# A transformer layer on one core: the order of out-projections, gate sums and row normalisation in the gate stage

## The edit

Four things change. Out-projection 3 gets a bank of its own (`banks[7]`), so that 2 and 3 stand behind each other on TensorE, and the inverse sums of batch 3 are spread ahead of the transposes of batch 0. The gate's column sums are computed ahead of the self attention's scores, into `pv`, and VectorE copies them out early. The transposes of the last three batches stand behind both out-projections, the last one behind the logits of batch 0, and the fillers between the logits go. The rows are normalised on ScalarE instead of VectorE (GpSimd computes the shift), VectorE's statistics of batches 2 and 3 stand behind the residual of batch 3, and all low parts of the normalised rows are taken on GpSimd.

```diff
-        gate_total = ps[:, 0, B * E:B * E + E]
+        gate_total = pv[:, 0:E]
...
+        OUT_BANKS = [5, 5, 5, 7]
...
# GpSimd
+            def rows_lo(b):
+                pool.wait_ge(norm_hi_ok, b + 1)
+                g.tensor_tensor(norm_lo[:, b], norm[:, b], norm_hi[:, b], ALU.subtract).then_inc(norm_lo_ok, 1)
...
-            inverse_roots(2)
-
-            pool.wait_ge(g_ok, 1)
-            for b in range(2):
-                pool.wait_ge(norm_hi_ok, b + 1)
-                g.tensor_tensor(norm_lo[:, b], norm[:, b], norm_hi[:, b], ALU.subtract).then_inc(norm_lo_ok, 1)
+            shifts(2)
+            for b in range(B):
+                rows_lo(b)
# ScalarE
-            gate_transposed(0)
-            attended_hi(3)
-            gate_transposed(1)
-            gate_transposed(2)
+            def normed_rows(b):
+                act.wait_ge(shift_ok, B + b + 1)
+                a.activation(norm[:, b], x_s[:, b], ACT.Identity, bias=shift[:, b:b + 1], scale=rstd[:, b:b + 1]).then_inc(normed[4], 1)
...
+            normed_rows(0)
+            gate_transposed(0)
+            attended_hi(3)
+            normed_rows(1)
+            gate_transposed(1)
+            gate_transposed(2)
             act.wait_ge(o2_mm, B)
-            for b in range(B - 1):
-                rows_hi(b)
+            rows_hi(0)
             gate_transposed(3)
-            rows_hi(B - 1)
+            rows_hi(1)
+            normed_rows(2)
+            normed_rows(3)
             act.wait_ge(g_sub, 1)
             a.activation(gsm[:, 2], gsm[:, 1], ACT.Exp).then_inc(g_exp, 1)
+            for b in range(2, B):
+                rows_hi(b)
             split_first(1, o2_mm)
# VectorE
-                link(v.tensor_tensor(norm[:, b], pv[:], bo_b[:], ALU.add))
+                link(v.tensor_tensor(norm[:, b], banks[OUT_BANKS[b]], bo_b[:], ALU.add))
...
+            def gate_statistics(b):
                 dve.wait_ge(resid_ok, b + 1)
-                statistics(b)
+                statistics(b, True)
...
+            dve.wait_ge(gate_mm, 1)
+            v.tensor_copy(gate_sum[:], gate_total).then_inc(gate_sum_ok, 1)
...
-            normed_batch(4, 0)
+            gate_statistics(0)
             self_bias(1)
             normalise(3)
             self_residual(1)
             attended_lo(3)
-            normed_batch(4, 1)
+            gate_statistics(1)
             self_bias(2)
             self_residual(2)
-            normed_batch(4, 2)
             self_bias(3)
             self_residual(3)
...
+            gate_statistics(2)
+            gate_statistics(3)
...
-            rows_lo(2)
             dve.wait_ge(g_mm, B - 1)
-            link(v.tensor_scalar(gate_sum[:], gate_total, -1.0, None, ALU.mult))
+            dve.wait_ge(gate_sum_ok, 1)
             for b in range(B - 1):
                 centred_logits(b)
-            normed_batch(4, 3)
-            rows_lo(3)
             link(centred_logits(B - 1))
+            dve.wait_ge(rstd_ok, 3 * B)
# TensorE
+                if b == 0:
+                    pe.wait_ge(gate_sum_ok, 1)
                 pe.wait_ge(tr_lo_ok[3], b + 1)
                 pe.wait_ge(att_lo_ok, 7)
-                if b:
+                if b in (1, 2):
                     pe.wait_ge(o2_out, b)
-                project(1, b, pv[:], o2_mm)
+                if b == B - 1:
+                    pe.wait_ge(ot_ok, B - 1)
+                project(1, b, banks[OUT_BANKS[b]], o2_mm)
...
+            pe.wait_ge(q2_act, 2)
+            gate_columns()
             scores2(0)
...
             out_project(1)
+            spread_inverse(3)
             turn_gate(0)
-            spread_inverse(3)
             out_project(2)
-            gate_columns()
+            out_project(3)
+            turn_gate(1)
+            turn_gate(2)
             gate_project(0)
-            turn_gate(1)
-            out_project(3)
+            turn_gate(3)
             gate_project(1)
-            turn_gate(2)
+            gate_project(2)
+            gate_project(3)
             pe.wait_ge(hi_ok, 1)
-            keep_busy(2)
-            gate_project(2)
-            keep_busy(2)
-            turn_gate(3)
-            keep_busy(2)
-            gate_project(3)
-            keep_busy(5)
+            pe.wait_ge(ot_ok, B)
+            keep_busy(5, 4)
             pe.wait_ge(g_ok, 1)
             nc.tensor.transpose(pv[0:B * E, 0:T], gsm[:, 3], ident[:]).then_inc(pt_g, 1)
-            keep_busy(13)
+            keep_busy(13, 7)
             pe.wait_ge(slot_ok, 1)
             nc.tensor.transpose(pk[:, 0:B * E], chosen[:, 2], ident[0:B * E, 0:B * E]).then_inc(slot_mm, 1)
-            keep_busy(3)
+            keep_busy(3, 7)
...
-                    pe.wait_ge(norm_lo_dve if pair else norm_lo_ok, 2)
+                    pe.wait_ge(norm_lo_ok, 2 * pair + 2)
```

More of the change, by code:

```diff
@@ L196, in decoder_layer @@
         q2_mm = sem("q2_mm"); k2_mm = sem("k2_mm"); v2_mm = sem("v2_mm")
-        norm_hi_ok = sem("norm_hi_ok"); norm_lo_ok = sem("norm_lo_ok"); norm_lo_dve = sem("norm_lo_dve"); ones_ok = sem("ones_ok"); resid_ok = sem("resid_ok"); first_hi_ok = sem("first_hi_ok"); first_lo_ok = sem("first_lo_ok");  spread_ok = sem("spread_ok")
+        norm_hi_ok = sem("norm_hi_ok"); norm_lo_ok = sem("norm_lo_ok"); ones_ok = sem("ones_ok"); resid_ok = sem("resid_ok"); first_hi_ok = sem("first_hi_ok"); first_lo_ok = sem("first_lo_ok");  spread_ok = sem("spread_ok")
         q2_act = sem("q2_act"); q2_out = sem("q2_out"); k2_out = sem("k2_out"); v2_out = sem("v2_out")
@@ L200, in decoder_layer @@
         o2_mm = sem("o2_mm"); o2_out = sem("o2_out")
-        g_mm = sem("g_mm"); g_sub = sem("g_sub"); g_exp = sem("g_exp"); g_ok = sem("g_ok"); pt_g = sem("pt_g")
+        g_mm = sem("g_mm"); gate_mm = sem("gate_mm"); gate_sum_ok = sem("gate_sum_ok"); g_sub = sem("g_sub"); g_exp = sem("g_exp"); g_ok = sem("g_ok"); pt_g = sem("pt_g")
         slot_ok = sem("slot_ok"); slot_mm = sem("slot_mm"); onehot_ok = sem("onehot_ok"); weighted_ok = sem("weighted_ok")
@@ L1058, in _ @@
             attended_lo(3)
-            normed_batch(4, 1)
+            gate_statistics(1)
             self_bias(2)
             self_residual(2)
-            normed_batch(4, 2)
             self_bias(3)
             self_residual(3)
-            def rows_lo(b):
-                dve.wait_ge(norm_hi_ok, b + 1)
-                v.tensor_tensor(norm_lo[:, b], norm[:, b], norm_hi[:, b], ALU.subtract).then_inc(norm_lo_dve, 1)
+            gate_statistics(2)
+            gate_statistics(3)
             def centred_logits(b):
@@ L1448, in gate_columns, with keep_busy @@
                 for k in range(KC):
-                    mm(gate_total, ones[:], gate_s[:, k], start=k == 0, stop=k == KC - 1)
-            def keep_busy(n):
+                    ins = mm(gate_total, ones[:], gate_s[:, k], start=k == 0, stop=k == KC - 1)
+                ins.then_inc(gate_mm, 1)
+            def keep_busy(n, bank):
                 for i in range(n):
-                    mm(po[:, 1], w_hi[:, 2, 0, 0:P], w_hi[:, 2, 1], start=True, stop=True, skip_group_check=True)
+                    mm(banks[bank], w_hi[:, 2, 0, 0:P], w_hi[:, 2, 1], start=True, stop=True, skip_group_check=True)
             def gate_project(b):
```

## What the kernel has to compute

```python
x = x + cross_attention(layernorm(x), ctx, key_bias, key_mask)   # ctx: 4 x 2048 x 512
x = x + self_attention(layernorm(x))    # probabilities and outputs clamped to [1e-7, 1 - 1e-7]
x = x + experts(layernorm(x))           # x: 4 x 128 x 512, float32

def experts(x):
    probs = softmax(x @ gate_w)                       # 8 experts
    g, m = top_k(transpose(probs), 32)                # each expert takes 32 rows of a batch
    xin = x[m]                                        # gathered rows
    h = gelu(xin @ w1) @ w2                           # 512 -> 2048 -> 512
    return bfloat16(zeros.at[m].add(g * h))
```

## Baseline

| what | value |
|---|---|
| time, median of 3 | 466.34 us (463.57 to 466.83) |
| the profiled execution | 467.46 us, span 465.7 us |
| granted TensorE clock, mean | 0.993 |
| TensorE busy | 437.9 us (94%) |
| VectorE busy | 370.5 us (80%) |
| ScalarE busy | 297.0 us (64%) |
| GpSimd busy | 88.1 us (19%) |

### Profiler output for the unedited kernel

One profiled execution on the slowest core, in us unless ns is written; L12 is line 12 of the kernel. 1 busy time (PEld: TensorE's weight loads), 2 busy tenths in 40 slices (PEclk: granted clock), 3 DMA queues, 4 the chain that ended last, 5 costly groups with the idle time before them and its releaser, 6 DMA issues.

```text
span 465.7 us, 9798 instructions
## 1 busy us (share of the span) xinstructions
PE 437.9 (94%) x3401; PEld 366.1 (79%) x3401; DVE 370.5 (80%) x508; ACT 297.0 (64%) x614; POOL 88.1 (19%) x100
## 2 busy tenths in 40 slices
PE   1899999999998999989997999999999999999994
PEld 1878888888887879868875787878878787878794
DVE  6778777777778876668867999898989898998862
ACT  1536666666665733667233888777777878777752
POOL 5301000000000032000104150504132240505002
PEclk9999999999999999999989999999999999999998
DMA  7891000000000922600000199999999999999002
GB/s 253 300 347 37 24 24 23 23 23 23 23 23 2 311 98 90 238 35 4 1 0 0 43 391 386 386 386 388 376 342 315 363 328 346 308 353 319 20 1 90
DMA packets 43537, 82.02 MB, mean 176 GB/s; under 512 B 3064, under 2 KB 4216, under 8 KB 43512
## 3 DMA queue, kind: packets, MB, share of 16 engines
q1 hardware_dynamic: 39320, 75.85, 46.5%
q10 hardware_dynamic: 4192, 5.83, 3.6%
HBM read 80.58 MB, written 1.10 MB: 175 GB/s over the span
## 4 chain that ended last, share of the span: by engine, by line
PE 85%; DVE 7%; issue 2%; DMA 2%; ACT 2%; POOL 0%; DVEq 0%; SPq 0%; ACTq 0%
PE po L1530 18%; PE pk L1530 11%; PE pv L1530 10%; PE pk L1196 9%; PE ps L1222 7%; PE pv L1206 6%; PE pv L1222 3%; PE ps L1284 3%; PE po L1556 3%; PE ps L1277 2%; PE po L1297 2%; PE pk L1222 1%; PE po L1222 1%; DMA ctx_s<-in_ctx_t 1%; PE ps L1575 1%
## 5 line engine op out<-in xcount | busy, mean ns | idle before, releaser
L1141 DVE TENSOR_TENSOR w_lo<-att_w,w_hi 128x2048 fp32r<-128x2048 f32 x60 | 137.9, 2307 | 21.6 <-ACT w_hi L660 21.6
L660 ACT CAST w_hi<-att_w 128x2048 fp32r<-128x2048 f32 x60 | 115.0, 1916 | 15.6 <-PE po L1530 15.6
L466 ACT ACTIVATE big_a<-ps,negm 128x128 f32<-128x128 f32 x176 | 62.3, 397 | 0.1
L1530 PE MATMUL po<-w_hi,ht_hi 128*128 128x512 f32 (+1 forms) x128 | 50.4, 393 | 0.0
L1530 PE MATMUL po<-w_hi,ht_lo 128*128 128x512 f32 (+1 forms) x128 | 48.7, 381 | 0.0
L1530 PE MATMUL po<-w_lo,ht_hi 128*128 128x512 f32 (+1 forms) x128 | 48.5, 379 | 0.0
L1196 PE MATMUL pk<-ctx_s,att_w 128*128 128x128 f32 x352 | 43.8, 285 | 1.3 <-DMA ctx_s<-in_ctx_t 1.3
L1196 PEld LDWEIGHTS pk<-ctx_s,att_w 128*128 128x128 f32 x352 | 41.9, 198 | 3.6 <-issue 1.8
L466 ACT ACTIVATION_READ_ACCUMULATOR big_a<-ps,negm 128x1 f32 x176 | 41.6, 236 | 0.0
L843 DVE TENSOR_REDUCE mc<-ps 128x8 f32<-128x1024 f32 x22 | 26.9, 1221 | 11.3 <-PE ps L1277 11.0
L401 POOL COPY q_now<-qk 128x512 f32 x10 | 7.7, 766 | 112.8 <-PE ps L1277 112.8
(11 more groups left out here) (312 smaller groups left out, 1020.7 us busy)
## 6 DMA issues: line engine op xcount, KB each, us to landing
att_w<-in_w SPq DMA_DIRECT2D x64, 1024.0 KB, 7.5
ctx_s<-in_ctx_t SPq DMA_DIRECT2D x11, 256.0 KB, 2.6
x_s<-in_x SPq DMA_DIRECT2D x4, 256.0 KB, 3.4
att_w<-in_wq SPq DMA_DIRECT2D x1, 1024.0 KB, 8.9
att_w<-in_wk SPq DMA_DIRECT2D x1, 1024.0 KB, 11.6
att_w<-in_wv SPq DMA_DIRECT2D x1, 1024.0 KB, 7.1
att_w<-in_sv ACTq DMA_DIRECT2D x1, 1024.0 KB, 7.8
att_w<-in_wo ACTq DMA_DIRECT2D x1, 1024.0 KB, 8.4
```

Source lines behind the costliest of these rows:

```text
L466: ins = a.activation(big_a[:, h], ps[:, c, g * P:(g + 1) * P], ACT.Exp, bias=negm[:, h:h + 1], accum_out=sums[:, h:h + 1])
L660: a.copy(w_hi[:, i % SLOTS], att_w[:, i]).then_inc(hi_ok, 1)
L1141: v.tensor_tensor(w_lo[:, i % SLOTS], att_w[:, i], w_hi[:, i % SLOTS], ALU.subtract).then_inc(lo_ok, 1)
L1530: ins = mm(dst, l, r, start=start and i == 0, stop=i == len(terms) - 1, skip_group_check=True)
```

## Timing with the edit

The kernel now needs 0.67% less time.

The changed kernel takes 463.1 us (median of 20 runs, 461.67 to 465.64) against 466.2 us before (463.57 to 468.35): ratio 0.9933, 95% interval 0.9917 to 0.9949, a gain of about 3.1 us. The profiled execution took 461.97 us, its span is 460.3 us.

What follows compares the result with a forecast made beforehand. The prediction took handovers between TensorE, VectorE and ScalarE in the gate stage to set the end. A softmax 5.5 us earlier, less about 2.0 us for logits at half clock, left 3.5 us gained: likeliest 462.6 us, 460.0 to 465.4.

Steps and rivals of the forecast that it cites:

- Out-projections 2 and 3 back to back end 4.3 us earlier: Gate stage, TensorE: with the second bank both run at 3.00 us each and end near 234.6 instead of 238.87.
- The softmax starts 5.5 us earlier if the clock holds: Gate stage up to the first softmax operation: at full clock it starts near 240.1 instead of 245.66.
- the 0.7 us added for two statistics on VectorE: Between out-projection 3 and the softmax: two statistics moved behind the residuals take back about 0.7 us.
- Two to three logits at half clock cost about 2.0 us: TensorE before the softmax: the clock falls with the fillers gone, adding about 2.0 us and leaving 3.5 us gained.
- GpSimd's added rows run beside the selection and end before the gather: Behind the softmax: GpSimd's added rows, like ScalarE's, should run beside the selection and end before the gather; no size given.
- The experts pass on what the gate stage gives: Behind the gate stage: TensorE runs dense in the experts, so the gate stage's gain reaches the end whole.
- The strongest way to slower: Selection and gather: the clock stays at half, adding about 4.5 us and giving 468 us; chance of slower 0.05.

## Review

### Why the prediction was right in its sum and wrong in its loss

The time came as forecast: 463.1 us, where 462.6 with a range of 460.0 to 465.4 was expected. The gain has the cause that was given; the loss set against it came from elsewhere, so that the sum is near by luck.

The main cause of the gain is that out-projection 3 ends 4.44 us earlier, since TensorE neither waits for its bank nor runs at a low clock in it. The second bank is shown to be a part of this. With one bank put back and all else as changed, TensorE waited 1.76 us for VectorE to clear the bank, out-projection 3 ended 2.0 us and the softmax started 2.4 us later, and the kernel took 464.72 us at a ratio of 0.9976 to the kernel before, against 0.9933 with two. That is about 2 of the 3.1 us gained (0.7 to 3.3 by the two intervals); in the profiled runs it is 1.3 of the 3.3 us at the first expert matmul. The other 2.4 of the 4.44 us were there with one bank too, so they come from the rest of the change: 0.9 us of earlier start and 1.5 us of clock. The new order on TensorE is the likely source, but it was not put back by itself.

*Out-projections 2 and 3 back to back end 4.3 us earlier.* Right: 4.44 us, counted from the first out-projection. 2.66 us are the earlier start, 1.78 us the clock, since out-projection 3 took 4.59 us at a granted clock of 0.57 before and 2.81 us at full clock after. The forecast credits both to the second bank, which the runs do not bear out: with one bank put back, out-projection 3 still took only 3.05 us at a granted clock of 1.00, behind a longer wait than before (1.76 us against 0.49). So the wait alone did not lower the clock. What else stood ahead of it before, and does not now, are gate sums, gate logits and transposes. The size of the clock's share rests on one profiled run of each kernel.

*The softmax starts 5.5 us earlier if the clock holds.* Right: 5.68 us, and the clock held up to there. From the end of out-projection 3 it took 5.55 us, where 5.5 were forecast. But the 0.7 us added for two statistics on VectorE are not on that path: VectorE waited 0.40 us for the last logits, and the path goes through the last transposes (0.63 us) and the logits of three batches (2.60 us). What normalisation on VectorE costs was not found: with it put back the softmax started 1.47 us later, but 1.25 us of that were a slower clock in that run.

*Two to three logits at half clock cost about 2.0 us.* This step failed. In the profiled run of the changed kernel the logits ran at full speed, 2.60 us for three batches. The clock fell behind them, to 0.59 in 238 to 242 us and 0.55 in 242 to 246, where the 13 fillers (unused matmuls meant to keep TensorE busy) became longer than VectorE's selection. The transpose of the slots (the places of the chosen rows), which waits behind them, lost 0.9 us; with 8 fillers 0.8 of that came back. In another run with the same TensorE instructions up to there, the logits did run partly at half clock, 3.62 us: the forecast loss can happen, at half its size. With fillers put back between the logits the clock stayed at 1.00 until 242, so their removal has a part in its fall. But they cost as much ahead of the softmax (0.94 us) as they save behind it, and the kernel took 464.0 us at a ratio of 0.9938.

*GpSimd's added rows run beside the selection and end before the gather.* This failed too in its first half, and it is the larger loss. All four subtractions had ended by 243.33 us, before the gather at 247.56. But without a wait for the softmax in GpSimd's queue the first two ran during the softmax, and two VectorE operations with both inputs in SBUF, the on-chip memory, lasted 0.92 and 0.96 us instead of 0.19 each: 1.5 us. With the subtractions held back behind the softmax both took 0.19 us again, which shows the cause. So 3.5 us were forecast as 5.5 less 2.0, and 3.3 us came as 5.68 less 1.5 less 0.9: a loss that was not foreseen stood in the place of the one expected, and its like size is luck.

*The losses do not come back by moving them.* Held back, GpSimd's four subtractions last 5.0 us and hold the selection's running sum instead (1.38 us for 0.41). With 8 fillers instead of 13 the slots' transpose comes 0.8 us earlier, but half clock reaches into the gather and costs 1.3 us. With both edits the kernel took 464.23 us, no better than the changed kernel.

*The experts pass on what the gate stage gives.* Right: 3.31 us at the first expert matmul, 3.1 us in the medians. The profiled spans differ by 5.4 us, but 2.2 us of that had come before anything was changed. The strongest way to slower, half clock through the whole gather, did not happen in the changed kernel; with fewer fillers a third of the gather showed it. Two of the forecast's own sums are slightly off: 3.5 us less than the 466.34 known then is 462.8 us, not 462.6, and 4.5 us on top of that is 467.3, not 468.

### What to carry to other kernels

Where one accumulator bank makes TensorE wait for its evacuation between two equal products, a second bank saves the wait. Do not credit it with the clock of the next product before that is tried: here that product ran at full clock behind a wait of 1.76 us, and at 0.57 behind one of 0.49 us with short matmuls ahead of it. Before work is moved to GpSimd, look where VectorE has operations with two SBUF inputs in the next few microseconds: tiny ones on the critical path can be held until a GpSimd operation ends (up to 1.24 us here). Count what was gained at each handover behind the change, from a point ahead of it, rather than by the whole span, and expect a stage of short matmuls to move by a microsecond from run to run with the clock. When a forecast sum comes out near, check each of its terms: here two were wrong and cancelled.

### What the runs showed of the hardware

- **VectorE held for whole GpSimd operations.** 32-column operations of 0.19 us took 0.51 to 1.24 us, and a running sum of 0.41 us took 1.38, each ending 0.05 to 0.3 us after a GpSimd subtraction of about 1.25 us. Operations with one SBUF input kept their time beside such a subtraction: a reduction its 0.19 us, the selection's maxima their 0.28 us. The Trainium skill (SBUF — State Buffer, section "Who interferes with whom") says that a VectorE instruction with two SBUF inputs contends with a GpSimd instruction that reads SBUF, and that the order of issue decides which of the two is blocked. These traces agree, with the numbers above: each held operation started after the subtraction did.
- **The fall of the clock is not at a fixed place in the program.** With the same TensorE instructions up to the last logits, three batches of logits took 2.60 us in one run (granted clock 1.00 in 234 to 238 us, 0.59 in 238 to 242) and 3.62 in another (0.90 and 0.50). The Trainium skill (TensorE: Matmul & The Clock Gate, section "What's actually happening") says that the clock follows how busy TensorE has been recently, and that the point of change varies from run to run. The two traces agree with the second; no run here shows the first by itself.
- **The clock of one product differed by more than its wait explains.** Out-projection 3 took 4.59 us at a granted clock of 0.57 behind gate sums, logits, transposes and an idle TensorE of 0.49 us; directly behind out-projection 2 and an idle 1.76 us it took 3.05 us at 1.00.
